# One slot order for the first batch, squares summed by head on ScalarE, and a buffer of its own for the last tile's parts

**Trace summary.** The page is one execution under the profiler, slowest core; times in us unless marked ns, Lnnn a source line. Parts: engine busy times, 40 slices in busy tenths (PEclk is TensorE's granted clock), DMA queues, the critical chain, the costliest instruction groups (busy, mean ns, idle before and its releaser), DMA issues.

```text
span 811.2 us, 14350 instructions
## 1 busy us (share of the span) xinstructions
PE 799.1 (99%) x5124; PEld 712.6 (88%) x5124; DVE 549.6 (68%) x1146; ACT 424.3 (52%) x765; POOL 391.7 (48%) x541
## 2 busy tenths in 40 slices
PE   9889999999999999999999999999999999999997
PEld 8678899999999999999998998899888888888886
DVE  5668787476577679568669868667785454454575
ACT  4866666566566656656656665643353232332322
POOL 2677686576567567567557656220010010110492
PEclk9999999999999999999999999999999999999999
DMA  8200010000000000000000000203110110100002
GB/s 334 100 27 2 23 38 1 1 8 2 1 7 2 1 2 6 2 1 7 1 2 8 1 2 1 78 1 68 63 40 1 40 40 1 40 0 1 2 1 104
DMA packets 8021, 21.50 MB, mean 27 GB/s; under 512 B 1544, under 2 KB 4232, under 8 KB 7824
## 3 DMA queue, kind: packets, MB, share of 16 engines
q1 hardware_dynamic: 7376, 20.51, 7.5%
q10 hardware_dynamic: 576, 0.08, 0.1%
HBM read 18.48 MB, written 2.11 MB: 25 GB/s over the span
## 4 chain that ended last, share of the span: by engine, by line
PE 86%; POOL 4%; issue 2%; DVE 2%; ACT 1%; POOLq 0%; DVEq 0%; ACTq 0%
PE ps_o L659 14%; PE ps_proj L536 8%; PE ps_proj L538 8%; PE ps_proj L537 8%; PE ps_s L536 6%; PE ps_s L537 6%; PE ps_s L538 6%; PE ps_turn L588 4%; PE ps_y L536 4%; PE ps_y L537 4%; PE ps_y L538 4%; PE ps_turn L606 3%; PE ps_turn L536 2%; PE ps_turn L537 2%; PE ps_turn L538 2%
## 5 line engine op out<-in xcount | busy, mean ns | idle before, releaser
L659 PE MATMUL ps_o<-vaug,probs 128*128 128x129 f32 x1024 | 135.9, 276 | 1.6 <-DVE o_rows L1268 1.0
L659 PEld LDWEIGHTS ps_o<-vaug,probs 128*128 128x128 f32 x1024 | 129.5, 192 | 8.4 <-issue 3.1
L983 ACT ACTIVATE ps_s<-ps_s,knorm 128x512 f32<-128x512 f32 x128 | 79.1, 656 | 104.2 <-PE ps_s L538 104.1
L1660 POOL TENSOR_TENSOR we_lo<-raw_e,we_hi 128x512 fp32r<-128x512 f32 x22 | 28.4, 1315 | 182.3 <-ACT we_hi L1026 182.3
L1605 POOL TENSOR_TENSOR root<-ssq,powers 128x4 f32<-128x4 f32 x76 | 77.7, 1022 | 68.4 <-DVE ssq L1229 66.4
L1264 DVE RECIPROCAL rden<-ps_o 128x2 f32<-128x2 f32 x128 | 21.6, 169 | 125.0 <-PE ps_o L659 124.6
L1234 DVE TENSOR_TENSOR prod<-ps_proj,cs 128x1024 f32<-128x1024 f32 x76 | 92.4, 1215 | 3.9 <-ACT sq L922 3.9
L536 PE MATMUL ps_proj<-w_hi,h_hi 128*128 128x512 f32 x192 | 83.2, 433 | 0.4 <-DVE h_lo L1178 0.4
L1621 POOL TENSOR_TENSOR prod<-prod 128x512 f32<-128x512 f32 x62 | 80.0, 1291 | 0.6 <-DVE prod L1234 0.6
L536 PE MATMUL ps_y<-wo_hi,oT_hi 128*128 128x256 f32 x256 | 75.8, 296 | 0.0
L538 PE MATMUL ps_proj<-w_hi,h_lo 128*128 128x512 f32 x192 | 75.7, 394 | 0.0
(11 more groups left out here) (211 smaller groups left out, 2194.3 us busy)
## 6 DMA issues: line engine op xcount, KB each, us to landing
raw_e<-in_we SPq DMA_DIRECT2D x8, 768.0 KB, 4.4
raw_p<-in_wqkv SPq DMA_DIRECT2D x6, 512.0 KB, 8.5
raw_e<-in_wo SPq DMA_DIRECT2D x4, 512.0 KB, 11.9
x_all<-in_x SPq DMA_DIRECT2D x1, 1792.0 KB, 7.8
out<-acc SPq DMA_DIRECT2D x3, 512.0 KB, 2.6
x_all<-in_wmod SPq DMA_DIRECT2D x1, 1024.0 KB, 10.4
gates_a<-gate_rows_dram SPq DMA_DIRECT2D x8, 128.0 KB, 2.9
gates_b<-gate_rows_dram SPq DMA_DIRECT2D x1, 1024.0 KB, 8.1
```

What stands on the lines that cost most here:

```text
L659: mm = pe.matmul(ps_o[:, h * (D + 1):(h + 1) * (D + 1)], probs[:, s % 2, at:at + P], vaug[b % 2][:, k, i // 2, :], start=(h == 0 and k == ...
L983: act.activation(ps_s[:, t, :], ps_s[:, t, :], ACT.Tanh, scale=knorm[:, b % 2, t, i // 2:i // 2 + 1]).then_inc(tanh_done, 1)
```

**Starting point.**

| quantity | before |
|---|---|
| median of 3 runs | 812.0 us (811.96 to 812.46) |
| the profiled execution, time | 812.97 us |
| the profiled execution, span | 811.2 us |
| TensorE (PE) busy | 799.1 us (99%) |
| VectorE (DVE) busy | 549.6 us (68%) |
| ScalarE (ACT) busy | 424.3 us (52%) |
| GpSimd (POOL) busy | 391.7 us (48%) |
| granted TensorE clock, mean | 0.996 of full |

**Reference program.**

```python
q, k = rope(h @ wq), rope(h @ wk)          # 16 query heads, 4 key heads of 128
q = q / (norm(q) + 1e-6) * query_scale     # the same for k; one norm for each token and head
scores = tanh((q @ k.T) * scale / 50) * 50
attn = softmax(where(abs(i - j) <= 128, scores, -inf))
x = x + ga * ((attn @ v) @ wo)
h = layernorm(x) * (1 + cb) + sb
# 8 experts (2 of them with low-rank additions), a router weight for each token and expert
x = x + gb * sum_e(w[e] * ((silu(h @ Wg[e]) * (h @ Wu[e])) @ Wd[e]))
```

**Modification.** In the first batch, slot 0's work is taken out of the slot loop on TensorE and ScalarE: TensorE does the two projections of slot 0 ahead of the eight products of the gate rows, and ScalarE squares the first of them between the tanh and the exponential of slot 0. GpSimd masks slot 0 after the norm and the rows of that first projection. The weight chunk loads 5 and 6 are split in slots 1 and 2 on VectorE in place of 0 and 1, the four gate steps move from slots 2, 4, 5, 6 to 4, 6, 7, 8, `x` comes in three transfers in place of two, and the first run of dummy products has 14 in place of 18. In all batches, the squares of a projection of queries or keys are done as four instructions of one head each that also sum their row, and VectorE's reduction is gone. In the last tile, the parts have their own buffer, so VectorE does not wait for GpSimd's sums, and GpSimd does the additions of the first two parts.

```diff
--- before.py
+++ after.py
@@ -66,10 +66,10 @@
 
 
 LOADS = [("w", 1), ("w", 0), ("w", 3), ("w", 2), ("w", 4), ("o", 0), ("w", 5), ("o", 1), ("o", 2), ("o", 3)]
-SLOT_SPLIT = {0: [5], 1: [6], 3: [7], 5: [8], 7: [9]}
+SLOT_SPLIT = {1: [5], 2: [6], 3: [7], 5: [8], 7: [9]}
 RAW_RING = 3
 
-GATE_STEPS = (2, 4, 5, 6)
+GATE_STEPS = (4, 6, 7, 8)
 
 
 
@@ -87,6 +87,8 @@
 
 H2_AFTER = [2, 4, 7, 8]
 SLOT_EXPERT = {57: [(0, 0)], 58: [(0, 1)], 60: [(0, 2)], 62: [(1, 0), (1, 1)], 63: [(1, 2)]}
+
+FIRST_LOW = (57, 58)
 
 ROUTE_FROM = {g: 16 * g + 24 for g in range(LATE)}
 SLOT_ROUTE = {ROUTE_FROM[g] + at: [(g, n)] for g in range(LATE - 1) for n, at in enumerate((0, 2, 3, 5, 6, 7, 8, 9, 10, 11, 12, 13, 14))}
@@ -340,6 +342,7 @@
         r_gt = [place(f"r_gt{n}", [P, 4, NE, NE], F32, offset) for n, offset in enumerate((raw_at + 10240, h2f_at, probs_at + BLOCK))]
         r_eq = [place(f"r_eq{n}", [P, 4, NE, NE], F32, offset + 1024) for n, offset in enumerate((raw_at + 10240, h2f_at, probs_at + BLOCK))]
         part = place("part", [P, 2, TT, E], F32, k_at[1] + 4 * 4 * E)
+        part_last = place("part_last", [P, 4, E], F32, k_at[1] + 4 * 4 * E + 4 * 2 * TT * E)
         lowA = place("lowA", [R, NL, 3, E], F32, wo_at)
         lowB = place("lowB", [R, NL, 3, E], F32, wo_at + 4 * NL * 3 * E)
         gates_b = place("gates_b", [P, B, E], F32, wo_at + 4 * H * E)
@@ -365,7 +368,7 @@
         ps_d = [ps_turn[:, 1, :], ps_o[:]]
         ps_last = [ps_turn[:, 1, 0:E], ps_y[:, 0:E], ps_o[:, 0:E], ps_s[:, 0, 0:E]]
 
-        x_in = [sem("x_first"), sem("x_rest")]
+        x_in = [sem("x_first"), sem("x_second"), sem("x_rest")]
         raw_in = [sem(f"raw_in{n}") for n in range(len(LOADS))]
         expert_in = [sem("expert_in0"), sem("expert_in1")]
         wmod_in = [sem("wmod_first"), sem("wmod_rest")]
@@ -401,7 +404,6 @@
         head_square, head_rotated, head_rooted, head_eps, head_inverse, head_sum, head_q, head_k, head_knorm, head_turned, head_hi, head_lo = (
             sem(f"head_{v}") for v in ("square", "rotated", "rooted", "eps", "inverse", "sum", "q", "k", "knorm", "turned", "hi", "lo"))
         square_ready = sem("square_ready")
-        summed = sem("summed")
         rotated = sem("rotated")
         root_ready = sem("root_ready")
         eps_added = sem("eps_added")
@@ -463,6 +465,7 @@
         base_done = sem("base_done")
         final_add = sem("final_add")
         last_add = sem("last_add")
+        first_add = sem("first_add")
 
         block = ctx.enter_context(nc.Block())
 
@@ -484,7 +487,8 @@
             for c in range(4, len(LOADS) - 1):
                 weights(c)
             sp.wait_ge(mod_rows, 1)
-            sp.dma_start(x_all[:, TT:NT, :], a["x"][:, TT:NT, :]).then_inc(x_in[1], 16)
+            sp.dma_start(x_all[:, TT:2 * TT, :], a["x"][:, TT:2 * TT, :]).then_inc(x_in[1], 16)
+            sp.dma_start(x_all[:, 2 * TT:NT, :], a["x"][:, 2 * TT:NT, :]).then_inc(x_in[2], 16)
             sp.dma_start(wr[:], a["wr"]).then_inc(small_in, 16)
             sp.dma_start(tri[:], a["tri"]).then_inc(small_in, 16)
             sp.dma_start(temp[:], a["temp"]).then_inc(small_in, 16)
@@ -524,7 +528,7 @@
                 sp.wait_ge(final_add, 2 * n + 2)
                 sp.dma_start(out[:, 4 * n:4 * n + 4, :], acc[n][:]).then_inc(out_done, 16)
             for at_t in range(4):
-                sp.wait_ge(last_add, at_t + 1)
+                sp.wait_ge(first_add, at_t + 1) if at_t < 2 else sp.wait_ge(last_add, at_t - 1)
                 sp.dma_start(out[:, 4 * LATE + at_t, :], acc[LATE][:, at_t, :]).then_inc(out_done, 16)
             sp.wait_ge(out_done, 16 * (LATE + 4))
 
@@ -764,7 +768,7 @@
 
             def slot(s):
                 units, turns = units_of(s), turns_of(s)
-                if live(s) and s:
+                if live(s):
                     scores(s)
                 if live(s - 2):
                     turn_o(s - 2)
@@ -801,7 +805,7 @@
                     pe.matmul(ps_s[:, 1, 0:P], probs[:, 0, 0:P], probs[:, 0, 0:P], start=True, stop=True, skip_group_check=True)
 
             pe.wait_ge(zeroed, 1)
-            keep_busy(18)
+            keep_busy(14)
             turn_h(0)
             pe.wait_ge(silu_c, 1)
             pe.wait_ge(wmod_in[0], 16)
@@ -821,13 +825,15 @@
             turn_head(3)
             project(0, HEAD + 1)
             scores(0)
+            for bb, p in units_of(0):
+                project(bb, p)
             for j, block_of in enumerate((2, 5)):
                 for k in range(KT):
                     mm = pe.matmul(ps_y[0:B, j * E:(j + 1) * E], scT[:, k, :],
                                    wmod_sb[:, k, block_of * E:(block_of + 1) * E],
                                    start=(j == 0 and k == 0), stop=(k == KT - 1), skip_group_check=True)
             mm.then_inc(mod_rows, 1)
-            for s in range(LAST + 1):
+            for s in range(1, LAST + 1):
                 slot(s)
 
             for m in range(NEXT, len(TILES)):
@@ -914,18 +920,13 @@
                                    ACT.Copy).then_inc(v_ready, 1)
                 else:
                     n = nth_of(b, p)
-                    if b == 0:
-
-                        if n >= 2:
-                            act.wait_ge(root_ready, n - 1)
-                        for h in range(4):
-                            squared = act.activation(sq[:, n % 2, h, :], ps_proj[:, u % 2, h * D:(h + 1) * D], ACT.Square,
-                                                     accum_out=ssq[:, n % 2, h:h + 1])
-                        squared.then_inc(square_ready, 1)
-                        return
-                    if n >= nth(1, 2):
-                        act.wait_ge(summed, n - 1 - nth(1, 0))
-                    act.activation(sq[:, n % 2].rearrange("p h d -> p (h d)"), ps_proj[:, u % 2, :], ACT.Square).then_inc(square_ready, 1)
+
+                    if n >= 2:
+                        act.wait_ge(root_ready, n - 1)
+                    for h in range(4):
+                        squared = act.activation(sq[:, n % 2, h, :], ps_proj[:, u % 2, h * D:(h + 1) * D], ACT.Square,
+                                                 accum_out=ssq[:, n % 2, h:h + 1])
+                    squared.then_inc(square_ready, 1)
 
             def head_squares(p):
 
@@ -1085,7 +1086,8 @@
                 for g in SLOT_UP.get(s, ())[:1]:
                     mid_head(g)
                 for c in SLOT_SPLIT.get(s, ()):
-                    split_w(c)
+                    if s > 1:
+                        split_w(c)
                 if s in SLOT_ROUTE_EXP:
                     route(*SLOT_ROUTE_EXP[s])
                 for g in SLOT_UP.get(s, ())[1:]:
@@ -1118,11 +1120,15 @@
             square(0, HEAD + 1)
             columns(1, ps_o[:])
             split_w(4)
-            for s in range(LAST + 1):
+            soft(0)
+            square(0, HEAD + 2)
+            expo(0)
+            square(0, HEAD + 3)
+            split_w(5)
+            act.wait_ge(mod_rows, 1)
+            act.activation(grow, ps_y[0:B, :], ACT.Copy).then_inc(gate_rows, 1)
+            for s in range(1, LAST + 1):
                 slot(s)
-                if s == 0:
-                    act.wait_ge(mod_rows, 1)
-                    act.activation(grow, ps_y[0:B, :], ACT.Copy).then_inc(gate_rows, 1)
             for m in range(NEXT, len(TILES)):
                 gate_of(2 * m)
                 if m in LATE_ROUTE_EXP:
@@ -1144,7 +1150,7 @@
         def _(dve):
             def norm_stats(b):
 
-                dve.wait_ge(x_in[0] if b == 0 else x_in[1], 16)
+                dve.wait_ge(x_in[min(b, 2)], 16)
                 if b:
                     dve.wait_ge(ln_rstd, b)
                 for t in range(TT):
@@ -1224,9 +1230,6 @@
                 t = unit(b, p)[2]
                 src = ps_proj[:, (NP * b + p) % 2, :].rearrange("p (h d) -> p h d", h=4).unsqueeze(1).broadcast_to([P, 2, 4, D])
                 dve.wait_ge(square_ready, n + 1)
-                if b:
-                    dve.wait_ge(root_ready, n - 1)
-                    dve.tensor_reduce(ssq[:, n % 2, :], sq[:, n % 2], AX_X, ALU.add).then_inc(summed, 1)
                 if n >= 2:
                     dve.wait_ge(rows_ready, n - 1)
                 else:
@@ -1366,7 +1369,7 @@
                 dve.wait_ge(router, STEPS * (n + 1))
                 if e == NE - 1 and n == LATE:
                     dve.wait_ge(base_done, 2 * n + half + 1)
-                if e == NE - 1 and 2 * n + half >= 2:
+                if e == NE - 1 and 2 <= 2 * n + half < 2 * LATE:
 
                     dve.wait_ge(final_add, 2 * n + half - 1)
                 for t in range(2):
@@ -1378,10 +1381,11 @@
                         if m == len(TILES) - 1:
                             src = ps_last[2 * half + t]
                             dve.wait_ge(last_ready, 2 * half + t + 1)
-                        dve.scalar_tensor_tensor(part[:, half, t, :], src, w, gates_b[:, 2 * n + half, :], ALU.mult, ALU.mult).then_inc(acc_done, 1)
```

(24 more changed lines are left out.)

**Estimate beforehand.** The prediction took TensorE to bound the kernel from about 48 to 800 us. Its terms 0.3 + 2.0 + 0.7 + 0.4 + 1.2 = 4.6 us gave 807.4 us, range 805.2 to 810.2.

**Effect.** Run time stayed within half a per cent, down by 0.47%.

| quantity | before | after |
|---|---|---|
| median | 812.39 us (811.96 to 813.15, 6 runs) | 808.61 us (808.01 to 810.01, 6 runs) |
| ratio after to before, with its 95% interval | | 0.9953 (0.9940 to 0.9965) |
| the profiled execution, span | 811.2 us | 806.3 us |
| PE, DVE, ACT, POOL busy | 799.1, 549.6, 424.3, 391.7 us | 795.3, 507.5, 462.2, 395.0 us |
| granted TensorE clock, mean of each execution | 0.996 in the profiled one | 1.000, 0.997, 0.999, 1.000, 0.999, 0.997 |

The change makes the kernel 3.8 us faster. The profiled execution after is the fastest of its six, with no stretch at the low clock. So the 4.9 us between the two spans are about 1 us more than the medians differ by, and what the traces show of the clock holds for these executions, not for all.

A forecast was written before the change was run, and what follows sets the result against it.

The forecast's parts named there:

- The main cause of the outcome: Slots 1 and 2: the time comes from TensorE's waits before scores 2, 2.43 us for GpSimd's rows and 1.41 us for queries.
- The pause itself: Before scores 2: with the projections of slot 0 some 1.9 us ahead, scores 2 starts 1.5 to 2.5 us earlier, say 2.0.
- The forecast cost of masking slot 0 later: First weighting in the first batch: the late mask costs up to 1 us there.
- The clock behind the pause: Over 40 to 48 us: a smaller hole probably spares part of the slow stretch, estimated at 1.7 us in all; 0.7 booked.
- Four dummy products fewer: First run of dummy products: four fewer save 0.4 us.
- VectorE less crowded: Around 66 us: VectorE is less crowded once the 70 reductions leave it, 0.3 us booked.
- a TensorE busy 319.62 of 320 us: Between 80 and 400 us: what the change does to the other engines is worth almost nothing.
- The end: Last tile: VectorE no longer waits 0.69 us for GpSimd's sums and loses two of four additions, about 1.2 us.
- The way to a slower kernel: ScalarE's 0.55 us more per projection delays TensorE, 0.1 us in each of 56 slots: 813 us; slower by over 0.2%: 0.06.

**Why the prediction was right, and where its sum was off.**

The prediction said 807.4 us, within 805.2 to 810.2, and faster. The measured median is 808.61 us.

**The main cause of the outcome, as forecast:** most of the time comes from the pause of TensorE in slots 1 and 2 of the first batch, ahead of the scores of slot 2. With the order of slot 0's work put back and all else of the change kept, the kernel took 811.35 us, 2.7 us more than the changed one, with the old waits back: 2.43 us for GpSimd's normed rows and 1.41 us for the low half of the turned queries. The whole change gives 3.8 us. In the changed kernel the two projections of slot 0 start right behind its scores (27.31 us), and the norm of the first one starts ahead of the mask (30.09 us), so the second group of rows is ready by the time the first is turned.

**The pause itself, for which the prediction booked 2.0 us:** the scores of slot 2 start 2.70 us earlier (41.02 against 43.72 us), of which 1.13 us is there already at the scores of slot 0, from the prologue. About 1.6 us is the pause's own. The forecast cost of masking slot 0 later, up to 1 us of waiting at the first weighting of values, was 0.92 us.

**The clock behind the pause, 0.7 us booked, was mis-sized:** from the scores of slot 2 to slot 3 the profiled execution gains another 1.5 us. It ran at the full clock from 42 to 48 us, where the kernel before had 0.59 and 0.56 of it from 44 to 48 us. With the first batch rearranged alone the profiled execution had the low clock there (0.51 and 0.63), and it gained nothing over the same stretch. The full clock does not always come: two of six executions of the changed kernel had a mean clock of 0.997, and they took 809.1 and 810.0 us, where the four others took 808.0 to 809.0. With the mask moved back ahead of the norm the kernel took 809.88 us, 1.3 us more, although the scores of slot 2 started only 0.14 us later relative to those of slot 0; its nine executions have mean clocks of 0.995 to 0.998. So the late mask, which I took for a cost of up to 1 us, seems to earn more than it costs: it puts 0.92 us of the idle time early and leaves one wait of 2.15 us where there would be waits of 1.91 and 1.41 us with 0.6 us of work between. But it only makes the full clock possible. The first batch rearranged alone has the same two waits, 0.92 and 2.16 us, and five of its eight executions had 0.997 or 0.998. That the shape of the pause decides is argued from these traces and clocks; no run changed the pause alone, and why one execution drops and the next does not is open.
The Trainium skill, "TensorE: Matmul & The Clock Gate", section "Part 1: The HAM clock gate (the 'warmup' mystery)", says that the clock has two levels and follows how busy the engine has been of late, and that the moment of its rise differs from run to run. The traces agree on the two levels: 0.50 and 1.00 are the outer values in the windows. That one kernel has executions with and without the drop is what these runs add.

**Four dummy products fewer, 0.4 us booked:** alone they gave nothing that can be told (811.87 us, ratio 1.0000, interval 0.9991 to 1.0010). In the profiled execution, one of the slower ones, the 1.25 us won in the prologue were there at the scores of slot 2 and gone at the first output projection, lost to the low clock. They need not be lost: with the order of slot 0 put back and the 14 dummy products kept, the trace was 1.00 us ahead at the scores of slot 2 and still 0.96 us in slot 3, although the clock was 0.50 from 44 to 46 us. What they give in the whole change was not run apart.

**VectorE less crowded, 0.3 us booked at 66 us, was the wrong place and too small:** with the squares by head alone the kernel took 811.89 us, 0.8 us less (ratio 0.9991, interval 0.9982 to 1.0001), and its trace ends 1.1 us earlier. The wait at 66 us stayed (0.73 us before, 0.72 us at 62 us after). The gain comes in steps of 0.1 us in later batches and of 0.7 us where the first expert's splits share VectorE. The argument that a TensorE busy 319.62 of 320 us has nothing to win was too strong, because its busy time read the same while the trace moved 0.3 us ahead within that stretch.

**The end, 1.2 us booked, is the step that failed:** "two of its four additions leave it: about 1.2 us". With the last tile's buffer and GpSimd's two additions alone the kernel took 812.77 us, as against 812.73 us before. VectorE was done 1 us earlier. But GpSimd, to which the two additions went, was busy with its own sums until 806.26 us and needed 0.8 us for each, so the first store was issued at 807.02 instead of 806.65 us and the second at 807.89 instead of 807.41. Three stores were then left to issue one behind the other, 1.32 us, and the last ended its issue at 809.2 instead of 809.45 us. I priced the engine that ended last in the chain of waits, and neither the engine that took over its work nor the store queue behind it.

**The way to a slower kernel** was that ScalarE's longer squares would delay what TensorE waits for. It did not come. ScalarE has 38 us more work, but with the squares alone TensorE shows no new wait on it.

The parts sum to the whole within their intervals: 2.2 us for the first batch alone, 0.8 us for the squares alone and 0.0 us for the end make 3.0 us of 3.8; each of these medians is uncertain by about 0.8 us. The clock can account for the rest, by few executions: the median of the first batch alone is one with the drop, and its three executions at 1.000 (809.3 to 809.6 us) are 3.3 us below the kernel before, 4.1 us with the squares added, where the two of the changed kernel at 1.000 (808.0 and 808.1 us) are 4.3 to 4.4. That is an estimate from three and two executions. That the forecast of 807.4 us came within 1.2 us of the median is in part luck, as the end was booked 1.0 to 1.2 us too high while the clock and the squares were booked too low.

Something was also lost on the way. The changed kernel is 4.23 us ahead of the one before in slot 3 and 3.50 us in slot 4, and 0.48 us of that is the new wait for the weight split that was moved from slot 1 to slot 2.

**What to carry to other kernels.**

When one engine is busy all through the body, look for the pause at the start in which it waits for a chain of the others, and move the head of that chain forward past work that nobody waits for (here the gate rows). Read how far the granted clock falls behind such a pause, in several executions, since two orders that started the next scores within 0.14 us of each other differed by 1.3 us in the median. At the end of a kernel, before you take arithmetic off the engine that ends last, price it on the engine that gets it, and count the stores that are still to be issued one after the other.

**What the runs showed of the hardware that was not expected.**

- A single wait of 2.16 us of TensorE, with one of 0.92 us some 4 us ahead of it, was followed by the low clock (0.51 from 42 to 44 us) with the first batch rearranged alone, and one of 2.15 us behind one of 0.92 us by the full clock in the changed kernel.
- The mean clock of one kernel differs between its executions, and the time with it: with the first batch rearranged alone, 1.000 with 809.3 to 809.6 us and 0.997 to 0.998 with 810.4 to 811.0 us.
- TensorE's busy time can hide progress. From 80 to 400 us it is 319.62 us before, after and with the squares alone, while with the squares alone the turns of output rows drift ahead from 0.10 to 0.42 us between slots 10 and 44 (113 to 381 us).
- Three stores of 128 KB in a row took 1.32 us of issue on SyncE, a single one 0.33 us, and the last landed about 1.8 us after its issue had ended.
- The same addition of 128x256 in float32 took 0.8 us on GpSimd and 0.43 us on VectorE.
